# GAT layers in 32-column tiles, four heads a visit, with v rows broadcast by DMA

### What does this kernel compute?

```python
def gat(feat_in, adj, W, b, w_src, w_dst, H_w, H_b):   # 12 heads of 32 columns
    h = einsum('bnd,ade->bane', feat_in, W)
    th = tanh(h)
    attn = einsum('bane,aeo->bano', th, w_src) + swapaxes(einsum('bane,aeo->bano', th, w_dst), 2, 3)
    attn = where(attn >= 0, attn, 0.2 * attn)
    attn = softmax(where(~adj[:, None], -999.0, attn), axis=-1)
    feat_out = einsum('banm,bame->bane', attn, h) + b
    feat_out = elu(swapaxes(feat_out, 1, 2).reshape(...))
    gate = sigmoid(feat_in @ H_w.T + H_b)
    return gate * feat_out + (1 - gate) * feat_in

def mha(x, Wq, bq, Wk, bk, Wv, bv, Wf, bf, adj):       # 6 heads of 64 columns
    probs = softmax(q @ k.T / 8 + where(adj, 0, -9e15))
    return (probs @ v) @ Wf + bf
```

### What was edited?

- Four heads form a group, and a graph is six visits of one group and two node tiles. The values go into four 32-column tiles of one PSUM bank, and the denominators, as matmuls of three columns of their own (`dden`), into another.
- The v rows are written to DRAM and read back into SBUF (`vb`) for all 128 partitions; the selector matmuls, their split into two parts and the VectorE step for it are gone.
- The weight operations read v from SBUF. The mask was and is bytes in SBUF.
- Biases are added by GpSimd from rows broadcast by DMA; the bias matmuls are gone, in the attention layer too. GpSimd also makes the values, scales the sums by the reciprocals (taken once a graph), and adds the last sum; ScalarE halves the gate.
- The tasks stand in one ring with the turning back of the graph before, three banks of sums and one of denominators. Transposes run two graphs ahead.
- The last two GAT layers are one loop of periods, with weights exchanged on the way.

The core of the diff:

```diff
-            def broadcast_v(i, s, a):
...
-                nc.tensor.matmul(vbc[a % 4][:, :], sel[:, a, :], vparts[:, s, :], start=True, stop=True).then_inc(vbc_done, 1)
-            def weighted_sums(i, s, p):
...
-                for t in range(NT):
-                    for a in range(2):
-                        last = nc.tensor.matmul(acc[64 * a:64 * a + 64, :], vals[:, s, t, 2 * p + a, :],
-                                                wts[:, p % 2, a, t, :], start=t == 0, stop=t == NT - 1,
-                                                tile_position=(0, 64 * a))
+            def attend(i, s, v):
+                g, half_of = v // 2, v % 2
+                pe.wait_ge(wts_ready, i * VISITS + v + 1)
...
+                for tt in range(2):
+                    t = 2 * half_of + tt
+                    for q in range(Q):
+                        nc.tensor.matmul(acc[32 * q:32 * q + 32, :], vals[:, s, t, Q * g + q, :], wts[:, v % 2, tt, q, :],
+                                         start=t == 0, stop=t == NT - 1, tile_position=(0, 32 * q))
+                    for q in range(Q):
+                        last = nc.tensor.matmul(den[32 * q:32 * q + GROUPS, :], dden[:, s, t, Q * g + q, 2 - g:5 - g],
+                                                wts[:, v % 2, tt, q, :], start=g == 0 and t == 0,
+                                                stop=g == GROUPS - 1 and t == NT - 1, tile_position=(0, 32 * q))
-                    nc.tensor.matmul(bank[:, 0:D], onesb[:, :], brow[:, cols], start=True, stop=False)
```

The queue of transfers, new functions and the order of a period:

```diff
+                def v_to_dram(g, s):
+                    sp.wait_ge(vrow_ready, g + 1)
+                    met(sp)
+                    for c in range(KC):
+                        sp.dma_start(vd[s, Q * c:Q * c + Q, :], vrow[32 * c:32 * c + Q, :]).then_inc(v_out, 16)
+                def v_load(g, s, q):
+                    sp.dma_start(vb[:, Q * q:Q * q + Q, :], vd[s, Q * q:Q * q + Q, :].partition_broadcast(P)).then_inc(v_in[q], 16)
+                def early_v(g, s):
+                    sp.wait_ge(v_out, 48 * (g + 1))
+                    met(sp)
+                    at_least(sp, wts_ready, (g - 1) * VISITS + 4)
+                    met(sp)
+                    v_load(g, s, 0)
+                    v_load(g, s, 1)
+                def late_v(g, s):
+                    at_least(sp, wts_ready, g * VISITS)
+                    met(sp)
+                    v_load(g, s, 2)
+                def period(i, s, prev, nxt, k2, k3):
+                    late_v(i, s)
+                    if k2 is not None:
+                        sp.wait_ge(wts_ready, i * VISITS + VISITS)
+                        met(sp)
+                        load_mask(s, adj_t[k2])
+                    if nxt:
+                        v_to_dram(i + 1, 1 - s)
+                        early_v(i + 1, 1 - s)
+                    if prev is not None:
+                        store(i - 1, prev)
+                    if k3 is not None:
+                        load_x(i + 1, 1 - s, k3)
```

VectorE's part, with GpSimd's scaling:

```diff
+            def weights(i, s, v, seen=None):
+                g, half_of = v // 2, v % 2
+                if half_of == 0:
+                    dve.wait_ge(v_in[g], 16 * i + 16)
...
+                if not (isinstance(i, int) and i == 0 and v < 2):
+                    dve.wait_ge(visit_done, i * VISITS + v - 1)
+                for tt in range(2):
+                    t = 2 * half_of + tt
+                    for q in range(Q):
+                        last = nc.vector.scalar_tensor_tensor(out=wts[:, v % 2, tt, q, :], in0=vb[:, Q * g + q, :],
+                                                              scalar=ucol[:, s, t, Q * g + q:Q * g + q + 1], in1=maskb[:, s, t, :],
+                                                              op0=ALU.max, op1=ALU.mult)
+                last.then_inc(wts_ready, 1)
+                def period(i, s, prev, nxt):
+                    weights(i, s, 0, loads(i + off, s))
+                    weights(i, s, 1)
+                    if prev:
+                        invert_dens(i - 1)
+                    if nxt == 2:
+                        stats(i + 2, s)
+                    weights(i, s, 2)
+                    weights(i, s, 3)
+                    if nxt == 2:
+                        neg_mean(i + 2)
+                    if prev:
+                        finish(i - 1, 1 - s)
+                    weights(i, s, 4)
+                    if nxt:
+                        dmax(i, s)
+                    weights(i, s, 5)
+            def scale_o(i):
+                pool.wait_ge(back_free, (i + 1) * NBACK)
+                pool.wait_ge(rcp_done, i + 1)
+                by_head = o1[:, :, :].rearrange("p t (a e) -> p t a e", e=E)
+                nc.gpsimd.tensor_tensor(by_head, by_head, rcp[:, :, :].unsqueeze(3).to_broadcast([P, NT, H, E]),
+                                        ALU.mult).then_inc(scaled, 1)
+                pool.wait_ge(scaled, i + 1)
+                nc.gpsimd.tensor_tensor(o1[:, :, :], o1[:, :, :], over_nodes(hbias), ALU.add).then_inc(o1_ready, 1)
```

More of the change, by code:

```diff
@@ L42 @@
 E = D // H
-PAIRS = H // 2
+Q = 4
+GROUPS = H // Q
+VISITS = 2 * GROUPS
 MH = 6
@@ L135, in program @@
         minus1 = sb("minus1", [P, 1])
+        half = sb("half", [P, 1])
         rstd = sb("rstd", [P, NT])
@@ L244, in met, with at_least, over_nodes, loads @@
             eng.sem_inc(waits_met[eng.engine], 1)
-        def first_graphs_stored(eng, graphs, n):
-            if not isinstance(graphs, int) or graphs > 0:
-                eng.wait_ge(stored, (graphs - B + n) * 16 + 1)
-        def walk(eng, gat, mha):
[L256 to L265, removed]
+        def at_least(eng, semaphore, value):
+            if not isinstance(value, int) or value > 0:
+                eng.wait_ge(semaphore, value)
+        def over_nodes(bias):
+            return bias[:, :].unsqueeze(1).to_broadcast([P, NT, D])
+        def loads(i, s):
+            return 8 * (i - s) + 16
+        def walk(eng, gat, mha):
+            gat(0, 1, 0)
+            mha(B)
+            gat(B, 2, B)
+        def gat_periods(eng, first, layers, pre, period, drain, new_layer, new_hbias):
+            pre(first)
+            period(first, 0, False, 2)
+            for layer in range(layers):
+                base = first + layer * B
+                period(base + 1, 1, True, 2)
+                with eng.Fori(0, B // 2 - 2) as j:
+                    for s in range(2):
+                        period(base + 2 + j * 2 + s, s, True, 2)
+                if layer < layers - 1:
+                    period(base + B - 2, 0, True, 2)
+                    new_layer(base + B, layer + 1)
+                    period(base + B - 1, 1, True, 2)
+                    period(base + B, 0, True, 2)
+                    new_hbias(base + B + 1, layer + 1)
+            end = first + layers * B
+            period(end - 2, 0, True, 1)
+            period(end - 1, 1, True, 0)
+            drain(end - 1, 1)
+        def bank_of(pos, s):
+            return ring[(s * NR + pos) % 2]
         def mha_units(eng, pre, at, drain):
@@ L283, in mha_units @@
             drain(B - 1, 1)
[L288 to L303, removed]
         @block.sync
@@ L350, in mha @@
-            def mha(src, before):
-                sp.dma_start(biasf[:, 0, 0:D], mha_bf).then_inc(m_bf_in, 16)
+                hbias_load(1 if first else 0)
+                zbias_load(1 if first else 0)
+                load_x(first, 0, 2)
+                v_to_dram(first, 0)
+                early_v(first, 0)
+                period(first, 0, None, True, 2, 3)
+                for layer in range(layers):
+                    base = first + layer * B
+                    period(base + 1, 1, 0, True, 3, 4)
+                    with sp.Fori(0, B // 2 - 3) as j:
+                        for s in range(2):
+                            k = 2 + j * 2 + s
+                            period(base + k, s, k - 1, True, k + 2, k + 3)
+                    period(base + 12, 0, 11, True, 14, 15)
+                    if layer < layers - 1:
+                        sp.wait_ge(stored, (base + off + 8) * 16 + 1)
+                        period(base + 13, 1, 12, True, 15, 0)
+                        period(base + 14, 0, 13, True, 0, 1)
+                        sp.wait_ge(task_free, (base + B) * NTASK)
+                        weights_in(2)
+                        sp.wait_ge(z_biased, base + B)
+                        zbias_load(2)
+                        period(base + 15, 1, 14, True, 1, 2)
+                        period(base + 16, 0, 15, True, 2, 3)
+                        sp.wait_ge(o1_ready, base + B)
+                        hbias_load(2)
@@ L352, in mha @@
+                end = first + layers * B
+                period(end - 3, 1, 12, True, 15, None)
+                period(end - 2, 0, 13, True, None, None)
+                period(end - 1, 1, 14, False, None, None)
+                store(end - 1, 15)
+            def mha(before):
```

(206 more changed lines are left out.)

636 lines of the change are left out of this document (236 added, 400 removed).

### Where does the old version spend its time?

One profiled execution on the slowest core, in us unless ns is written; L12 is line 12 of the kernel. 1 busy time (PEld: TensorE's weight loads), 2 busy tenths in 40 slices (PEclk: granted clock), 3 DMA queues, 4 the chain that ended last, 5 costly groups with the idle time before them and its releaser, 6 DMA issues.

```text
span 3662.9 us, 52061 instructions
## 1 busy us (share of the span) xinstructions
PE 3512.7 (96%) x15616; PEld 1777.6 (49%) x15616; DVE 2996.7 (82%) x5699; ACT 1552.5 (42%) x2914; POOL 1027.7 (28%) x742
## 2 busy tenths in 40 slices
PE   8999999997999999999998999999996999999997
PEld 4444444443555555555554444444442444444443
DVE  6999999995666676676665899999997799999998
ACT  3333333324665665665663333333331333333331
POOL 3332222321222222222223233232232322233221
PEclk9999999998999999999999999999998999999999
DMA  1111001102001001001001111011101010111100
GB/s 48 38 40 40 31 31 40 37 20 78 30 30 58 29 29 58 29 29 58 29 18 62 32 38 40 31 36 35 37 32 54 29 32 31 40 37 40 33 30 26
DMA packets 114534, 137.28 MB, mean 37 GB/s; under 512 B 5220, under 2 KB 113253, under 8 KB 114408
## 3 DMA queue, kind: packets, MB, share of 16 engines
q1 hardware_dynamic: 105608, 123.76, 10.3%
q10 hardware_dynamic: 8800, 12.21, 1.0%
HBM read 85.62 MB, written 50.33 MB: 37 GB/s over the span
## 4 chain that ended last, share of the span: by engine, by line
PE 70%; DVE 2%; issue 2%; ACT 1%; DVEq 0%; DMA 0%; POOL 0%; ACTq 0%; SPq 0%
PE bank L449 18%; PE bank L412 14%; PE bank L527 6%; PE bank L539 5%; PE bank L560 5%; PE bank L548 4%; PE bank L520 4%; PE bank L572 3%; PE bank L439 3%; PE bank L460 2%; PE bank L424 2%; PE bank L410 1%; DVE wts L917 1%; PE bank L403 1%; PE bank L419 1%
## 5 line engine op out<-in xcount | busy, mean ns | idle before, releaser
L917 DVE SCALAR_TENSOR_TENSOR wts<-bank,ucol,maskb 128x512 f32<-128x512 f32 x2304 | 1565.7, 743 | 100.5 <-ACT vals L664 79.0
L449 PE MATMUL bank<-wts,vals 128*64 128x512 f32 x4608 | 1057.5, 601 | 11.2 <-DVE wts L917 8.3
L412 PE MATMUL bank<-wcat,hnT 128*128 128x384 f32 x2304 | 812.1, 489 | 0.0
L449 PEld LDWEIGHTS bank<-wts,vals 128*64 128x64 f32 x4608 | 307.5, 137 | 621.4 <-issue 613.9
L412 PEld LDWEIGHTS bank<-wcat,hnT 128*128 128x128 f32 x2304 | 432.6, 192 | 229.7 <-issue 27.0
L677 ACT ACTIVATE accT<-bank 128x512 f32<-128x512 f32 x288 | 172.1, 598 | 717.9 <-PE bank L449 717.9
L1212 POOL TENSOR_SCALAR hn<-ex,rinv 128x512 f32<-128x512 f32 x384 | 265.6, 692 | 730.8 <-DVE rinv L1058 433.7
L1066 DVE COPY wts<-bank 128x512 f32<-128x512 f32 x384 | 260.4, 679 | 174.5 <-PE bank L548 173.7
L1162 POOL TENSOR_SCALAR gate<-gate 128x1536 f32<-128x1536 f32 x48 | 70.8, 1475 | 965.7 <-ACT gate L652 965.7
L776 ACT ACTIVATE ex<-o,nmax 128x512 f32<-128x512 f32 x384 | 275.8, 718 | 150.2 <-DVE nmax L1050 140.9
L1050 DVE CUSTOM_DVE_ANT_0 o<-bank,negm 128x512 f32<-128x512 f32 x384 | 263.7, 687 | 60.2 <-PE bank L539 41.3
(11 more groups left out here) (108 smaller groups left out, 4193.5 us busy)
## 6 DMA issues: line engine op xcount, KB each, us to landing
out<-res SPq DMA_DIRECT2D x64, 768.0 KB, 3.6
xin<-out SPq DMA_DIRECT2D x42, 768.0 KB, 4.6
maskb<-adj_t SPq DMA_DIRECT2D x48, 256.0 KB, 2.8
res<-out SPq DMA_DIRECT2D x16, 768.0 KB, 4.7
xin<-x SPq DMA_DIRECT2D x14, 768.0 KB, 4.5
xin<-out ACTq DMA_DIRECT2D x6, 768.0 KB, 6.1
maskb<-adj SPq DMA_DIRECT2D x16, 256.0 KB, 6.5
wcat<-gat_w ACTq DMA_DIRECT2D x3, 1152.0 KB
```

What stands on the lines that cost most here:

```text
L412: last = nc.tensor.matmul(bank[:, 0:D], hnT[:, c, t * P:(t + 1) * P], wcat[:, c, cols], start=False, stop=c == KC - 1)
L449: last = nc.tensor.matmul(acc[64 * a:64 * a + 64, :], vals[:, s, t, 2 * p + a, :], wts[:, p % 2, a, t, :], start=t == 0, stop=t == NT - 1, ...
L917: last = nc.vector.scalar_tensor_tensor(out=wts[:, a // 2 % 2, a % 2, t, :], in0=vbc[a % 4][:, :], scalar=ucol[:, s, t, a:a + 1], in1=mask ...
```

### How long did it take before?

| what | value |
|---|---|
| device time, two runs | 3662.44 and 3660.90 us |
| span of the profiled execution | 3662.9 us |
| PE busy | 3512.7 us, 96% |
| DVE busy | 2996.7 us, 82% |
| ACT busy | 1552.5 us, 42% |
| POOL busy | 1027.7 us, 28% |
| 2900 to 3600 us (last GAT layer): PE, DVE, POOL busy | 700.0, 642.9, 199.4 us of 700 |
| 960 to 1900 us (attention layer): PE, DVE, POOL busy | 915.2, 641.1, 266.9 us of 940 |
| 2800 to 2900 us (between the last two layers): PE busy | 72.0 us of 100 |

### Did it help?

The edit cost 21.8% of the run time.

The kernel after takes 4461.15 us against 3661.67 us: a ratio of 1.2185, 95% interval 1.2155 to 1.2215. It is slower by 22%, where 3450 us were forecast. The spacing of the `dmax` reductions, one per graph, gives the period of a graph in the GAT layers: a median of 67.2 us, against 50.1 before.

The account below looks back on a forecast made before the run. VectorE's loop, taken as 47 us a graph, was to replace TensorE's about 50 as the bound. Savings of 144 us (48 graphs x 3), about 60 for merged layers and perhaps 5 for attention gave about 3450 us, between 3320 and 3570.

Parts of the forecast that it names:

- trip of the v rows: New wait in VectorE's loop: a small write to DRAM, then a 1 MB load behind the mask load, estimated at 8.5 us.
- the weighted sums keep their price: TensorE's 6 x 3.58 us a graph stay if four 32-column tiles run side by side, half the time for denominators.
- TensorE would need 44 us a graph: TensorE, about 50 us before, loses broadcasts (4.0 us), bias matmuls (1.4) and two turnings back (0.9).
- VectorE's loop: VectorE's 37 to 41 us of work plus the v rows' round trip: 45.5 to 49.5 us, taken as 47, overtaking TensorE.
- 48 weight operations at 29 to 33 us: VectorE's weights per graph: 33 us at 0.68 us each, perhaps 29 from SBUF.
- GpSimd's eight long operations should fit into the period: GpSimd's long operations in a graph were expected to fit within its period; no separate time was added.
- The way to the other side: GpSimd's traffic slows weights by a tenth, trip 12 us, loop 55 us, kernel about 3840 us; slower by over 2%: 0.05.
- merged last layers: Joining the last GAT layers drops one drain and refill, saving about 60 us.
- the attention layer 5: The attention layer was expected to gain perhaps 5 us.

### Why was the prediction wrong?

**The main cause.** The kernel became slower, 4461 instead of 3662 us, in the first place because its weight operations (`max(v, u) * mask`, 48 a graph on VectorE) now read both v and the mask from SBUF while GpSimd does twice its former work there (27.1 us a graph where nothing delays it, against 14.2 before). Of the 2304 weight operations 284 stood still beside a GpSimd operation until that had ended, mostly 3.9 us instead of 0.74, 868 us in excess. Changing nothing but the place of v in the kernel before, from PSUM to an SBUF tile, raised it from 3661 to 4093 us. In the kernel after, the opposite edit alone, with a filled PSUM bank standing in for v, brought 4461 down to 4006 us.

**The second cause.** 4006 us is still 345 us above the kernel before. There the loop of waits through VectorE, GpSimd and TensorE, together with the late trip of the v rows through DRAM, set the pace. With v's stand-in in PSUM, VectorE computing the next graph's score maximum (`dmax`) ahead of the finish of the last graph, and the v rows sent ahead of the mask load, the kernel took 3575 us. With the same order and early trip, but v in SBUF, it took 4324 us. So order and trip give 138 us while v is in SBUF and 431 once it is in PSUM; neither cause alone accounts for the whole.

The Trainium skill, "SBUF — State Buffer", section "Who interferes with whom", states that a VectorE instruction with two SBUF inputs contends with a GpSimd instruction that reads SBUF, and that one with at most one SBUF input outside the two-port modes does not. The traces agree on both sides: 0.74 us for all 979 weight operations that ran beside GpSimd in the kernel before, with v in PSUM, and up to 4.0 us in the kernel after, with v in SBUF.

**Step by step.**

- That the weighted sums keep their price in four 32-column tiles held: 3.44 us a visit, forecast from 3.58.
- That TensorE would need 44 us a graph without the broadcasts and bias matmuls nearly held: it was busy for 45.5 us where its granted clock was 1.00 (the kernel of 3575 us), and for 49.5 in the kernel after, where the clock was 0.87. But TensorE was no longer what set the pace.
- The trip of the v rows, forecast at 8.5 us, measured 9.18 us in one graph and 7.8 us a graph on the mean: held.
- That VectorE's loop would take over held. Its size failed: the prediction put 48 weight operations at 29 to 33 us, 33 being a price read where v stood in PSUM; they took 50.2 us (2411 us over 48 graphs). That they might come down to 29 us with v in SBUF did not show either: eight that met no GpSimd operation took 5.39 us, or 0.67 each, against 0.68 before. This one term is as large as the miss, 17 to 21 us where 67.2 exceed the forecast 47 by 20.2, and 48 graphs of 20.2 us make 970 of the 1011 us. But with it put right the period fell only to 58.2 us, since the loop below stood behind it.
- "GpSimd's eight long operations should fit into the period" failed as an argument. They did fit in time, but they collided with VectorE. The way to the other side that the prediction named put a tenth on each weight operation and 3840 us on the kernel; measured were a half and 4461 us.
- The loop was summed from VectorE's own work and one trip, at 45.5 to 49.5 us. With the holds away a graph still took 58.2 us, since VectorE computed the next graph's maximum behind the finish of the last, and this waited for GpSimd, while TensorE waited for the maximum. Moving both the order and the trip gave 48.7 us; the order alone gave 57.9, the trip alone 58.2.
- The merged last layers were to save 60 us and the attention layer 5. The time outside 48 periods fell from 3662 - 48 x 50.1 = 1257 us to 4461 - 48 x 67.2 = 1235 us, by 22 us in all. At the seam of the last two layers the spacings of `dmax` show 38 us saved (44.7 us beyond two periods before, 6.3 after), and the attention layer from its first to its last score maximum took 1079 us against 1085. What the rest lost at the other fills and drains was not traced; the longer period is not the reason, as the kernel of 3575 us with its 48.7 us spends as much outside them (3575 - 48 x 48.7 = 1237 us).

What stays open: why a period of 48.7 us holds 3.2 us in which TensorE is idle, and how much of that is the loop between TensorE and `dmax`. The stand-in operand was a bank filled once; what it costs to bring the real v rows into PSUM by another way than TensorE's broadcast was not tried, so no run shows a usable kernel faster than the one before.

### What carries over to other kernels?

Before an operand of a VectorE operation is moved from PSUM to SBUF, or work is moved to GpSimd, look at both together: with two SBUF operands a meeting cost VectorE up to the length of the GpSimd operation (3.2 us here), and the busy share of neither engine shows it beforehand. The trace of the kernel before had one sign of it. Its small product for the normalization, 128x4 with both operands in SBUF, took 0.15 us in 45 of 48 cases and 3.38 us in the three that lay over a GpSimd operation of 3.42 us, so that its mean stands out:

```profile
L886 DVE SCALAR_TENSOR_TENSOR nmr<-mv,rstd 128x4 f32<-128x4 f32 x48 | 17.0, 355 | 6.9 <-POOL rstd L1146 6.9
```

When engines feed each other once a period, mend the loop's waits together: with v's stand-in in PSUM the order alone and the trip alone gave 46 and 3 us, both 431. With the collisions still there, the same reordering alone cost 235 us.

### What did the runs show of the hardware that was not expected?

- A tiny operation is held like a large one. In the kernel after with v's stand-in in PSUM (4006 us) the 128x4 product for the normalization (two SBUF operands), 0.16 us when clear, met a GpSimd operation in 46 of 48 cases and took 3.4 us:

```profile
L978 DVE SCALAR_TENSOR_TENSOR nmr<-mv,rstd 128x4 f32<-128x4 f32 x48 | 157.6, 3284 | 254.5 <-POOL rstd L1191 254.5
```

- The waiting is not always on VectorE's side. In the kernel after, GpSimd's bias operation lasted 8.14 us from 3696.8 us (median of its 48: 8.04): eight weight operations ran unhindered beside it until 3701.7, and it ended 3.3 us later, near the 3.47 us that it takes with v in PSUM. Most others in the same kernel lasted 2.8 to 3.9 us and held a weight operation. What decides between the two was not found.

```profile
3696.82 8.14 POOL L1207 TENSOR_TENSOR gate<-zb,zbias 128x1536 f32<-128x1536 f32 x1 [10.78 <-ACT zb L721]
```

- VectorE operations with one operand were not held: in the kernel after, statistics over 384 columns took 0.53 us in the 155 cases beside GpSimd and 0.55 in the 101 without.
- A matmul with three columns costs as much as one with 32: 0.86 us for eight of either.
- TensorE's granted clock fell where it waited: its mean was 0.87 from 3000 to 4400 us in the kernel after, a mixture of its two levels (1.2 and 2.4 GHz), with TensorE busy for 1032 of 1400 us and waiting in every graph. It was 1.00, the 2.4 GHz level, from 2700 to 3400 us in the kernel of 3575 us, with TensorE busy for 654 of 700 us. Right after one of its waits in the kernel after (3.3 us idle before the first row), eight matmuls took 1.71 us instead of 0.86:

```profile
3767.51 1.07 PE bank L496 x8
3768.57 1.69 PE bank L499 x8
3770.26 1.71 PE bank L496 x8
```
